# Leaf products of a sorted tree layer: weight tiles of 128 columns and 128 rows, Relu on VectorE

### What is the reference?

```python
cur = jnp.zeros((N,), jnp.int32)
for _ in range(DEPTH):                       # DEPTH = 4
    score = jnp.einsum('nd,nd->n', xf, node_w[cur]) + node_b[cur]
    cur = 2 * cur + 1 + (score >= 0).astype(jnp.int32)
leaf = cur - N_NODES
sel = jax.nn.one_hot(leaf, N_LEAVES, dtype=xf.dtype)
hidden_all = jax.nn.relu(jnp.einsum('nd,ldh->lnh', xf, w1) + b1[:, None, :])   # d = 256, h = 64
hidden = hidden_all * sel.T[:, :, None]
out = jnp.einsum('lnh,lho->no', hidden, w2) + sel @ b2
...
attn = jax.nn.softmax(jnp.einsum('bqd,bkd->bqk', q, k) * scale, axis=-1)
return jnp.einsum('bqk,bkd->bqd', attn, v)
```

### What does the change do?

The first product of a leaf takes 128 columns of weights instead of 64 (the second 64 output rows are not read). The second takes 128 rows instead of 65; its other operand grows to 128 rows, set once to zero under the row of ones. The Relu with the bias moves from ScalarE to VectorE, where it is issued after the copy of the next transposed rows, and the register load of the leaf's number loses its bounds.

```diff
--- before.py
+++ after.py
@@ -1870,7 +1870,7 @@
         xg = [st.sb(f"xg{u}", [P, BLK, D]) for u in range(RING)]
         y = [st.sb(f"y{u}", [P, BLK, D]) for u in range(RING)]
         xT = [st.sb(f"xT{u}", [P, DC, P]) for u in range(3)]
-        ht = [st.sb(f"ht{u}", [HIDDEN + 1, P]) for u in range(2)]
+        ht = [st.sb(f"ht{u}", [P, P]) for u in range(2)]
         banks = st.ps("banks", [P, 8, 512])
         ps_w, ps = banks[:, 0:2, :], banks[:, 2:4, :].rearrange("p u (j i n) -> p u j i n", j=TPB, i=2)
         ps_count, ps_before = banks[:, 4, 0:TL], banks[:, 5, 0:TL]
@@ -1938,7 +1938,9 @@
                 for x in end:
                     pool.memset(x[:, :, 0:PAD], 0.0).then_inc(pads_done, 1)
                 for u, x in enumerate(ht):
-                    pool.wait_ge(pads_done, 6 + u)
+                    pool.wait_ge(pads_done, 6 + 2 * u)
+                    pool.memset(x[HIDDEN:, :], 0.0).then_inc(pads_done, 1)
+                    pool.wait_ge(pads_done, 7 + 2 * u)
                     pool.memset(x[HIDDEN:HIDDEN + 1, :], 1.0).then_inc(pads_done, 1)
                 pool.wait_ge(slot_ready, 1)
                 for r in range(TREES):
@@ -2000,7 +2002,7 @@
                     if n >= 2:
                         pe.wait_ge(h_done, n - 1)
                     for c in range(DC):
-                        mm = pe.matmul(ph[0:HIDDEN, n % 2, 0:P], here[n % 4][:, c * HIDDEN:(c + 1) * HIDDEN], xT[n % 3][:, c, :],
+                        mm = pe.matmul(ph[:, n % 2, 0:P], here[n % 4][:, c * HIDDEN:c * HIDDEN + P], xT[n % 3][:, c, :],
                                        start=c == 0, stop=c == DC - 1)
                     mm.then_inc(h_full, 1)
 
@@ -2008,7 +2010,7 @@
                     pe.wait_ge(h_done, n + 1)
                     if n >= 2:
                         pe.wait_ge(y_evac, n - 1)
-                    pe.matmul(po[:, n % 2, 0:D], ht[n % 2][:], here[n % 4][0:HIDDEN + 1, W1_COLS + 1:], start=True, stop=True).then_inc(o_full, 1)
+                    pe.matmul(po[:, n % 2, 0:D], ht[n % 2][:], here[n % 4][:, W1_COLS + 1:], start=True, stop=True).then_inc(o_full, 1)
 
                 def q_tile(t):
                     if t % TPB == 0:
@@ -2020,7 +2022,7 @@
                     if t % TPB == TPB - 1:
                         mm.then_inc(q_full, 1)
 
-                pe.wait_ge(pads_done, 8)
+                pe.wait_ge(pads_done, 10)
                 turned(0)
                 turned(1)
                 first_layer(0)
@@ -2055,18 +2057,13 @@
                     if n >= 4:
                         act.wait_ge(o_full, n - 3)
                     col = SLOTS // P * r + g
-                    which = act.value_load(leaves[0:1, col:col + 1], min_val=0, max_val=LEAVES - 1)
+                    which = act.value_load(leaves[0:1, col:col + 1])
                     act.copy(here[n % 4][:], table[r % 2][:, bass.ds(which, 1), :].rearrange("p l n -> p (l n)")).then_inc(w_here, 1)
 
                 act.wait_ge(leaf_ready, 1)
                 weights(0)
                 weights(1)
                 for n in range(N):
-                    act.wait_ge(h_full, n + 1)
-                    if n >= 2:
-                        act.wait_ge(o_full, n - 1)
-                    act.activation(ht[n % 2][0:HIDDEN, :], ph[0:HIDDEN, n % 2, 0:P], ACT.Relu,
-                                   bias=here[n % 4][0:HIDDEN, W1_COLS:W1_COLS + 1]).then_inc(h_done, 1)
                     if n + 2 < N:
                         weights(n + 2)
                     t = n - 2 * NG - 1
@@ -2134,11 +2131,22 @@
                         dve.wait_ge(h_full, n - 2)
                     dve.tensor_copy(xT[n % 3][:], tp[:, n % 2, 0:D].rearrange("p (c n) -> p c n", c=DC)).then_inc(x_evac, 1)
 
+                def relu(n):
+                    dve.wait_ge(h_full, n + 1)
+                    if n >= 2:
+                        dve.wait_ge(o_full, n - 1)
+                    dve.tensor_scalar(ht[n % 2][0:HIDDEN, :], ph[0:HIDDEN, n % 2, 0:P], here[n % 4][0:HIDDEN, W1_COLS:W1_COLS + 1], 0.0,
+                                      ALU.add, ALU.max).then_inc(h_done, 1)
+
+                dve.wait_ge(pads_done, 10)
                 x_copy(0)
                 x_copy(1)
+                relu(0)
                 for n in range(N):
                     if n + 2 < N:
                         x_copy(n + 2)
+                    if n + 1 < N:
+                        relu(n + 1)
                     m = block_of(n)
                     if n % NG % BLK == 0 and m >= RING:
                         dve.wait_ge(y_stored[m % RING], DMA * (m // RING))
```

### What does the profiler show before the change?

The page is one execution under the profiler, slowest core; times in us unless marked ns, Lnnn a source line. Parts: engine busy times, 40 slices in busy tenths (PEclk is TensorE's granted clock), DMA queues, the critical chain, the costliest instruction groups (busy, mean ns, idle before and its releaser), DMA issues. The chain is left out here.

```text
span 2797.6 us, 38458 instructions
## 1 busy us (share of the span) xinstructions
PE 2209.5 (79%) x11770; PEld 1445.0 (52%) x11814; DVE 1723.6 (62%) x4000; ACT 1078.4 (39%) x1833; POOL 741.3 (26%) x680
## 2 busy tenths in 40 slices
PE   6899939986999842299396699999668887399957
PEld 4233427862333422188255599999642335265635
DVE  5777457776777457532345788988759993332324
ACT  3355410012555320233121477777444663133311
POOL 2210100013100033254000355555325552511220
PEclk9899969997999966599699799999888998555569
DMA  4333116026332000233400455555443331444410
GB/s 160 94 76 70 31 44 287 0 65 224 74 68 64 21 6 4 85 106 107 145 0 31 162 207 187 208 214 202 139 156 77 82 66 42 174 126 161 127 51 30
DMA packets 163975, 291.87 MB, mean 104 GB/s; under 512 B 40449, under 2 KB 130305, under 8 KB 157185
## 3 DMA queue, kind: packets, MB, share of 16 engines
q1 hardware_dynamic: 142288, 160.68, 19.3%
q0 software_dynamic: 21552, 129.58, 13.0%
HBM read 215.21 MB, written 74.19 MB: 103 GB/s over the span
## 5 line engine op out<-in xcount | busy, mean ns | idle before, releaser
L1186 PE MATMUL l2f_e_banks<-l2f_e_xT,l2f_e_w1p 128*128 128x256 f32 x2208 | 270.5, 284 | 1.8 <-DVE l2f_e_w1p L1359 1.8
L1186 PEld LDWEIGHTS l2f_e_banks<-l2f_e_xT,l2f_e_w1p 128*128 128x128 f32 x2208 | 268.3, 193 | 2.2 <-issue 2.2
L925 PE MATMUL l0f_e_po<-l0f_e_w_parts,l0f_e_x_parts 128*128 128x512 f32 x768 | 177.2, 394 | 44.5 <-DVE l0f_e_w_parts L953 44.5
L630 DVE CUSTOM_DVE_ANT_0 l1x_a_junk<-l1x_a_s,l1x_mb 128x512 bf16<-128x512 f32 x256 | 164.8, 688 | 61.9 <-PE l1x_a_s L530 61.9
L630 DVE CUSTOM_DVE_ANT_0 l0x_a_junk<-l0x_a_s,l0x_mb 128x512 bf16<-128x512 f32 x256 | 164.8, 688 | 57.1 <-PE l0x_a_s L530 57.0
L925 PEld LDWEIGHTS l0f_e_po<-l0f_e_w_parts,l0f_e_x_parts 128*128 128x128 f32 x768 | 146.3, 191 | 75.2 <-issue 44.7
L605 ACT ACTIVATE l1x_a_prob<-l1x_a_st 128x1024 f32<-128x1024 f32 x128 | 130.8, 1026 | 115.4 <-PE l1x_a_st L545 114.5
L605 ACT ACTIVATE l0x_a_prob<-l0x_a_st 128x1024 f32<-128x1024 f32 x128 | 130.8, 1026 | 114.0 <-PE l0x_a_st L545 113.1
L634 DVE TENSOR_REDUCE l3x_a_maxes<-l3x_a_s 128x1 f32<-128x512 f32 x256 | 158.2, 681 | 25.0 <-PE l3x_a_s L530 24.7
L1365 DVE TENSOR_TENSOR l2f_e_ht<-l2f_e_hidden,l2f_e_ht 128x256 fp32r<-128x256 f32 x184 | 163.2, 896 | 1.2 <-ACT l2f_e_ht L1247 0.3
L605 ACT ACTIVATE l3x_a_prob<-l3x_a_st 128x1024 f32<-128x1024 f32 x128 | 126.2, 1024 | 94.8 <-PE l3x_a_st L542 94.8
(11 more groups left out here) (551 smaller groups left out, 4691.9 us busy)
## 6 DMA issues: line engine op xcount, KB each, us to landing
leaf_x<-l0f_e_zero SPq DMA_DIRECT2D x12, 1024.0 KB, 27.1
l3f_t_xg<-leaf_x SPq DMA_DIRECT2D x21, 512.0 KB
leaf_y<-l3f_t_y SPq DMA_DIRECT2D x21, 512.0 KB, 3.2
l3f_t_table<-tleaf SPq DMA_DIRECT2D x3, 3080.0 KB
l1f_w<-e1rows SPq DMA_DIRECT2D x8, 1024.0 KB
norm<-back SPq DMA_DIRECT2D x16, 512.0 KB, 7.0
qk_parts<-l0x_p_parts POOLq DMA_DIRECT2D x16, 384.0 KB
l0x_qs<-qk_parts SPq DMA_DIRECT2D x96, 64.0 KB, 3.4
```

The lines of the kernel that those rows point to most:

```text
L630: dve.tensor_tensor_reduce(out=junk[:, T % 2, :], in0=ps_s[:, T % SBANKS, :], in1=mb[:, (g // GROUPS * TPB if per_row else 0) + qt, :], sc ...
L925: mm = pe.matmul(po[:, t % BANKS, :], x_parts[:, xp, c, t * P:(t + 1) * P], w_parts[u][:, wp, c, :], start=n == 0 and c == 0, stop=n == le ...
L1186: mm = pe.matmul(ph[n][:, s % HB, 0:BW], w1p[:, wp, c, n, j, :], xT[u][:, xp, c, b * BW:(b + 1) * BW], start=i == 0 and c == 0, stop=i == ...
```

### What were the times without the change?

| | |
|---|---|
| time, median of 3 runs (lowest to highest) | 2799.46 us (2797.47 to 2802.3) |
| profiled execution: time / span | 2799.22 us / 2797.6 us |
| busy share of the span: TensorE (PE) / weight load (PEld) | 79% / 52% |
| VectorE (DVE) / ScalarE (ACT) / GpSimd (POOL) | 62% / 39% / 26% |
| mean granted TensorE clock | 0.854 |

### Faster or slower?

The edit saved 4.6% of the run time.

The changed kernel takes 2673.76 us (median of 4 runs, 2670.83 to 2674.4), the kernel before 2800.88 us beside it: a ratio of 0.9544, 95% interval 0.9528 to 0.9561, 127.1 us less. The mean granted clock of the profiled execution went from 0.854 to 0.893, its span from 2797.6 to 2672.5 us.

What follows compares the result with a forecast made beforehand. TensorE's half clock bounds the leaf products; at full clock TensorE and VectorE jointly limit a group near 1.45 us. Removing 93 x 1.16 = 108 us, less a few us of waits, gives 2799 - 105 = 2694 us, range 2668 to 2745.

Steps and rivals of the forecast that it cites:

- The clock is the limit and will rise: Leaf products: TensorE is the limit at clock 0.50; with 128 by 128 weight tiles it rises to 1.0 for nearly all 93 groups.
- Zeros and unread columns might not count: Leaf products: clock stays 0.50 and the Relu comes 0.1 us later per group, ending at 2808 us; chance of slower 0.05.
- Nothing is saved if the clock stays low: Leaf products: the streamed columns stay the same, so wider weight tiles save nothing if the clock stays at 0.50.
- 1.45 us a group: Leaf products: VectorE and TensorE become joint limits near 1.45 us a group, from 2.61 us, removing 108 us over 93 groups.
- A few us of waits on transfers: Leaf products: DMA engine share rises from 0.42 to 0.76 at 1.8 times the rate, charged with a few us of waits.
- The Relu and the register loads give nothing by themselves: Leaf products: the register loads and the ScalarE queue have slack, so changing them gives nothing by itself.
- The gather of the values behind the stretch stays: After the last leaf group: the 36 us with the gather of the values stay.
- The gain forecast, 105 us: Whole kernel: the net saving predicted, taking about 2799 us to 2694 us.

### Why was the prediction right, and where it missed?

The main cause: with fuller weight tiles TensorE was granted 2.4 GHz in the leaf products, where it had been held at 1.2 GHz. The granted clock went from 0.50 to 1.00, a group from 2.62 to 1.10 us in steady state, and the stretch from 256.2 to 129.6 us, 126.6 us less where the medians of the kernels differ by 127.1 us. Widening the first product's columns alone took the kernel from 2801.08 to 2678.74 us at a clock of 1.00, while moving the Relu and taking the bounds off the register loads, with the old tiles, left it at 2800.41 us at a clock of 0.50.

- **The clock is the limit and will rise (predicted; held).** The prediction read it from two stretches: TensorE busy for 60.00 of 60 us at 0.50 with tiles of 128 by 64 and 65 by 128, against 0.92 at 49.95 of 60 us with full ones. The runs bear it out, and add that either widened product is enough: with the second product's rows alone the kernel took 2702.68 us, also at 1.00. A busy TensorE was thus no sign of a fast one. The Trainium skill's page "TensorE: Matmul & The Clock Gate" (Part 1: The HAM clock gate) gives 1.2 GHz for an idle engine and 2.4 GHz for a busy one. The trace of before differs: TensorE was busy by its records for 60.00 of 60 us, and at 1.2 GHz throughout the 256.2 us of the stretch; here the measurement decides. Part-filled tiles do not always bring the low clock: an earlier attention stage of the same trace, with bf16 tiles of 96 and 98 rows and f32 tiles of 32 columns, had 1.00 at 25.77 of 30 us busy. Two stretches were thus thin ground for the step from shape to clock, and what in the old mix of tiles held the clock down was not separated further.
- **Zeros and unread columns might not count (the named way to the other side; it fell).** The widened rows hold zeros, and with them alone the clock rose to 1.00.
- **Nothing is saved if the clock stays low (missed).** The reason given was that the streamed columns are the same. Right behind a long wait for rows in the changed kernel the granted clock was 0.52, and a group of full tiles took 2.14 us there, against 2.62 us with the old tiles at 0.50; with the columns alone widened it was 2.13 us at 0.50. So the shape saved 0.48 us a group without the clock.
- **1.45 us a group (mis-sized; 1.10 measured).** This step failed in size. The sum halved the 2.61 us of a group to 1.31 and then let VectorE set the pace with gaps between its instructions. Two things were wrong. First, 2.62 us held pauses that the new tiles do not have: the weight loads paused twice a group around the 64-column tile, 0.33 us each at 1.2 GHz and 0.17 us each at 2.4, on the way to the tile of 64 columns and on the way back. With 64 columns kept, a group took 1.43 us at the full clock; with 128 columns the pauses were gone and it took 1.10 us. So the wider tile paid twice, by the clock and by about 0.33 us a group of weight loading that nothing hid. The Trainium skill's page "TensorEngine Tiling (Array Packing)" (Key Properties) says that a change of tiling mode drains TensorE. The pauses of 0.17 us around the 64-column tile, and none around 128-column ones at the same clock, fit that if a tile of 64 columns counts as another mode, which no run here shows. Second, VectorE did not set the pace: in steady groups its three instructions (0.42, 0.42 and 0.34 us) ran without gaps, and with the Relu left on ScalarE, where VectorE had idle time, the same 1.10 us a group was reached.
- **A few us of waits on transfers (mis-sized).** The term was taken from the mean share of the DMA engines, 0.42 times 1.8. TensorE waited 13.7 us for rows, 9.4 us more than the 4.3 us before, and 12.77 us of it at once: a 3080 KB table load had been issued on the same queue just ahead of a block of rows. From 2490 to 2500 us, behind the wait, the mean clock was 0.76. Without that load no wait was over 0.95 us. At the old pace the same collision cost 4.3 us.
- **The Relu and the register loads give nothing by themselves (held).** Alone they gave a ratio of 0.9996 (0.9983 to 1.0009). On top of full tiles they may be worth some 7 us (2680.47 us without them against 2673.76 us with them, with intervals that just overlap); which of the two parts that is was not tried.
- **The gather of the values behind the stretch stays (held).** It is the same 16 indirect transfers by GpSimd, started after the last store, and from the last copy of a result to the first GpSimd copy of the attention 34.4 us passed in both kernels.

The groups were put 0.35 us too long, about 33 us in all, and the waits too short. These two misses have opposite signs; that they partly cancel is luck. The gain forecast, 105 us, came out at 127.

About 14 of the 129.6 us are neither steady groups (93 times 1.10 is 102 us) nor waits. By the starts of their transposes, the 16 groups that also transpose q hold 4.3 us of it, the three behind the long wait 3.0 us and the first two 2.2 us; the rest is in short delays of single groups and at the two ends of the stretch.

### What carries over to other kernels?

An engine that is busy all the time may still run at half its clock: look at the granted clock beside the busy share, stretch by stretch, and where it is at 1.2 GHz in dense work with part-filled weight tiles, try filling them, with zeros or with columns that nobody reads. Here that made a group shorter at either clock: 2.14 us in place of 2.62 at 1.2 GHz, and at 2.4 GHz 1.10 us in place of the 1.43 with 64 columns kept. Keep neighbouring matmuls at one tile width, since going from 128 columns to 64 and back exposed two pauses of the weight loads, 0.33 us a group at 2.4 GHz. And when a stage becomes twice as fast, look for the one big transfer that the old pace had mostly hidden: the same table load cost a wait of 4.3 us before and of 12.77 us after.

### What did the runs show of the hardware that was not expected?

- A weight tile of 64 columns between tiles of 128 made the weight loads pause on the way to it and back (0.17 us each at 2.4 GHz, 0.33 us at 1.2 GHz), and a group took 1.43 us in place of 1.10 at 2.4 GHz; a tile of 65 rows did not do this.
- Full tiles were faster even at the low clock: 2.14 us a group at 0.52, against 2.62 us at 0.50.
- Rows of zeros in both operands were enough for the higher clock: 1.00 in place of 0.50, with the second product's rows alone widened.
- Widening only the first product gave as much as widening both, with the Relu left on ScalarE (2678.74 and 2680.47 us).
